# The second seven token tiles of a GNN and mixture-of-experts kernel, as one group or as groups of four and three

### Which function is being tuned?

```
x: (6250, 256), src, dst: edges; 8 experts, 256 -> 512 -> 256, two per token
xn  = layernorm(x)
xt  = (xn @ weight) as 4 heads of 64
a   = softmax over heads of leaky_relu(xt[src].attn_l + xt[dst].attn_r)   # per edge, first 6250 edges
x   = x + broadcast over heads of sum_h a[h] * xt[dst][h]
xn2 = layernorm(x)
p   = softmax(xn2 @ gate_w + gate_b); the two largest are kept as weights
out = x + sum over experts e of w[e] * (gelu(xn2 @ W1[e] + b1[e]) @ W2[e] + b2[e])
```

### Which lines change?

Group 1 (tiles 7 to 13) becomes groups 1 (tiles 7 to 10) and 2 (tiles 11 to 13), each with a level of its own, so that later groups are numbered one higher. The 28 gathers of tiles 7 to 20 are still issued in one row ahead of the first group's scatters; those of tiles 21 to 27 follow the scatters of tiles 11 to 13. In the plan each later seven has a base five slots higher, one step of `back` stands a slot earlier (15 for 16), the last group's `back` starts at slot 55 instead of 50, and the part level is counted after tile 33 instead of tile 32.

```diff
-SIZES = (7, 7, 7, 7, 7, 7, 7)
-FULL = (0, 1, 2, 3, 4)
-PART = 5
+SIZES = (7, 4, 3, 7, 7, 7, 7, 7)
+FULL = (0, 1, 2, 3, 4, 5)
+PART = 6
...
-BASES = {3: 13, 4: 23, 5: 33, 6: 43}
+BASES = {4: 18, 5: 28, 6: 38, 7: 48}
-BACK = ((7, 1, 1), (8, 2, 1), (9, 1, 0), (10, 0, 1), (12, 0, 1), (16, 1, 1), (18, 1, 0))
+BACK = ((7, 1, 1), (8, 2, 1), (9, 1, 0), (10, 0, 1), (12, 0, 1), (15, 1, 1), (18, 1, 0))
...
-FIRST_FRONT = {1: ((4, 0, 4), (5, 0, 10)), 2: ()}
-FIRST_BACK = {1: (), 2: ((10, 2, 1), (11, 1, 0), (12, 0, 1), (14, 1, 1), (15, 1, 0), (18, 1, 0)),
-              6: ((50, 1, 1), (51, 2, 1), (52, 1, 0), (53, 0, 1), (54, 1, 1), (55, 1, 0), (57, 1, 0))}
-FIRST_RANKS = {1: (8, 9), 2: (12, 18), 6: (53, 56)}
-STARVED = {7: ((2, 0, 4), (1, 1, 6)), 8: ((1, 1, 4), (2, 0, 5), (1, 1, 1), (2, 0, 5), (2, 1, 2))}
+FIRST_FRONT = {1: ((2, 0, 4), (3, 0, 10)), 2: (), 3: ()}
+FIRST_BACK = {1: (), 2: (), 3: ((10, 2, 1), (11, 1, 0), (12, 0, 1), (14, 1, 1), (15, 1, 0), (18, 1, 0)),
+              7: ((55, 1, 1), (56, 2, 1), (57, 1, 0), (58, 0, 1), (59, 1, 1), (60, 1, 0), (62, 1, 0))}
+FIRST_RANKS = {1: (5, 6), 2: (7, 8), 3: (12, 18), 7: (58, 61)}
+STARVED = {4: ((2, 0, 4), (1, 1, 6)), 5: ((1, 1, 4), (2, 0, 10)), 6: ((1, 1, 1), (3, 0, 4), (2, 1, 6)),
+           7: ((2, 1, 4), (3, 0, 10)), 8: ((2, 1, 1), (3, 1, 2))}
...
             for g in range(1, GROUPS):
-                until = START[min(GROUPS, g + 2)]
+                until = START[min(GROUPS, max(4, g + 2))] if g != 2 else issued
                 gathers(issued, until)
                 issued = until
                 scatters(g, START[g], START[g + 1])
```

More of the change, by code:

```diff
@@ L48 @@
 RANKS, ONE_HOT = 10, 17
-FIRST_FRONT = {1: ((4, 0, 4), (5, 0, 10)), 2: ()}
-FIRST_BACK = {1: (), 2: ((10, 2, 1), (11, 1, 0), (12, 0, 1), (14, 1, 1), (15, 1, 0), (18, 1, 0)),
-              6: ((50, 1, 1), (51, 2, 1), (52, 1, 0), (53, 0, 1), (54, 1, 1), (55, 1, 0), (57, 1, 0))}
-FIRST_EXPS = {1: ((4, 0, 1),), 2: ((7, 0, 1),)}
-FIRST_SQUARES = {1: ((6, 0, 7),), 2: ((8, 0, 7),)}
-FIRST_NORMS = {1: ((7, 0, 7),), 2: ((10, 2, 2), (11, 2, 1))}
-FIRST_RANKS = {1: (8, 9), 2: (12, 18), 6: (53, 56)}
-STARVED = {7: ((2, 0, 4), (1, 1, 6)), 8: ((1, 1, 4), (2, 0, 5), (1, 1, 1), (2, 0, 5), (2, 1, 2))}
+FIRST_FRONT = {1: ((2, 0, 4), (3, 0, 10)), 2: (), 3: ()}
+FIRST_BACK = {1: (), 2: (), 3: ((10, 2, 1), (11, 1, 0), (12, 0, 1), (14, 1, 1), (15, 1, 0), (18, 1, 0)),
+              7: ((55, 1, 1), (56, 2, 1), (57, 1, 0), (58, 0, 1), (59, 1, 1), (60, 1, 0), (62, 1, 0))}
+FIRST_EXPS = {1: ((2, 0, 1),), 2: ((4, 0, 1),), 3: ((6, 0, 1),)}
+FIRST_SQUARES = {1: ((3, 0, 4),), 2: ((5, 0, 3),), 3: ((7, 0, 7),)}
+FIRST_NORMS = {1: ((5, 0, 4),), 2: ((7, 0, 3),), 3: ((10, 2, 2), (11, 2, 1))}
+FIRST_RANKS = {1: (5, 6), 2: (7, 8), 3: (12, 18), 7: (58, 61)}
+STARVED = {4: ((2, 0, 4), (1, 1, 6)), 5: ((1, 1, 4), (2, 0, 10)), 6: ((1, 1, 1), (3, 0, 4), (2, 1, 6)),
+           7: ((2, 1, 4), (3, 0, 10)), 8: ((2, 1, 1), (3, 1, 2))}
 LAST_EXP, WEIGHTS = 12, 16
@@ L392, in load_x @@
         def load_x(engine, g):
-            if g:
-                engine.wait_ge(s_x2, g)
+            users = [f for f in range(g) if OWN[f] < OWN[g] + SIZES[g] and OWN[g] < OWN[f] + SIZES[f]]
+            if users:
+                engine.wait_ge(s_x2, users[-1] + 1)
             for seven, t0, t1, i in pieces_of(g):
@@ L495, in _ @@
             load_x(sp, 1)
+            load_x(sp, 2)
             sp.wait_ge(a_out, len(ITEMS))
@@ L713, in square @@
                 for i in range(n_g):
-                    if i == 3 and 1 <= g < LAST:
+                    if i == min(3, n_g - 1) and 2 <= g < LAST:
                         load_x(act, g + 1)
```

### What did one profiled run look like?

The page is one execution under the profiler, slowest core; times in us unless marked ns, Lnnn a source line. Parts: engine busy times, 40 slices in busy tenths (PEclk is TensorE's granted clock), DMA queues, the critical chain, the costliest instruction groups (busy, mean ns, idle before and its releaser), DMA issues.

```text
span 622.7 us, 13197 instructions
## 1 busy us (share of the span) xinstructions
PE 490.3 (79%) x3089; PEld 425.1 (68%) x3089; DVE 361.9 (58%) x1187; ACT 303.9 (49%) x680; POOL 312.3 (50%) x352
## 2 busy tenths in 40 slices
PE   4697999478220799997997999999999999999200
PEld 4565666258220588986886989999999999999200
DVE  1687559024683485875676657454443567776632
ACT  2473885235332666756756767644444444444000
POOL 6500008567337777377377451700000777777773
PEclk9797999769655699997997999999999999999755
DMA  7929697673516547357356362632223689998862
GB/s 250 362 79 332 185 284 221 216 239 83 165 43 212 150 145 246 118 171 232 105 196 194 121 211 85 212 102 86 69 86 111 178 239 292 271 289 258 259 202 85
DMA packets 84886, 114.97 MB, mean 185 GB/s; under 512 B 12940, under 2 KB 72788, under 8 KB 84688
## 3 DMA queue, kind: packets, MB, share of 16 engines
q1 hardware_dynamic: 49136, 54.98, 28.6%
q0 software_dynamic: 13440, 34.36, 18.6%
q10 hardware_dynamic: 22240, 24.80, 11.7%
HBM read 64.70 MB, written 49.47 MB: 183 GB/s over the span
## 4 chain that ended last, share of the span: by engine, by line
PE 43%; DVE 15%; issue 13%; POOL 11%; DMA 8%; ACT 6%; ACTq 1%; SPq 1%; POOLq 0%; DVEq 0%
POOL dispatched_rows L620 5%; PE bank L1468 5%; PE bank L1444 5%; PE bank L1469 5%; PE bank L1476 5%; PE bank L1349 5%; PE bank L1448 5%; PE bank L1445 5%; PE bank L1457 5%; PE bank L1311 3%; DMA xr<-x,edge 2%; DMA gx<-src_scores,edge 2%; DVE gx L1060 2%; DMA xin<-dispatched_rows 2%; POOL gx L634 2%
## 5 line engine op out<-in xcount | busy, mean ns | idle before, releaser
L634 POOL DMA_INDIRECT gx<-expert_rows,posi x98 | 100.7, 1028 | 108.3 <-DMA expert_rows<-yb 85.1
L620 POOL DMA_INDIRECT dispatched_rows<-gx,posi x98 | 104.9, 1070 | 87.8 <-DVE posi L1156 35.9
L1247 DVE TENSOR_TENSOR xTlo<-bank,xThi 128x256 fp32r<-128x256 f32 x105 | 44.4, 423 | 132.9 <-ACT xThi L766 131.7
L1468 PE MATMUL bank<-w2hi,hThi 128*128 x420 | 106.9, 287 | 0.9 <-DVE yb L1274 0.8
L1469 PE MATMUL bank<-w2lo,hThi 128*128 x420 | 106.0, 284 | 0.0
L1444 PE MATMUL bank<-w1hi,xThi 128*128 x210 | 95.4, 454 | 2.5 <-issue 1.1
L775 ACT ACTIVATE hb<-bank 128x512 f32<-128x512 f32 x105 | 62.8, 598 | 62.1 <-PE bank L1448 61.9
L766 ACT ACTIVATE xThi<-bank 128x256 fp32r<-128x256 f32 x105 | 40.2, 383 | 102.0 <-PE bank L1311 100.6
L1445 PE MATMUL bank<-w1lo,xThi 128*128 x210 | 85.8, 409 | 0.0
L1468 PEld LDWEIGHTS bank<-w2hi,hThi 128*128 128x128 f32 x420 | 80.8, 192 | 6.0 <-issue 1.3
L1469 PEld LDWEIGHTS bank<-w2lo,hThi 128*128 128x128 f32 x420 | 81.1, 193 | 4.9
(11 more groups left out here) (209 smaller groups left out, 783.9 us busy)
## 6 DMA issues: line engine op xcount, KB each, us to landing
xin<-dispatched_rows SPq DMA_DIRECT2D x105, 128.0 KB
expert_rows<-yb ACTq DMA_DIRECT2D x105, 128.0 KB
xa<-x SPq DMA_DIRECT2D x7, 896.0 KB, 7.5
gnn_rows<-gx ACTq DMA_DIRECT2D x7, 896.0 KB
xr<-gnn_rows SPq DMA_DIRECT2D x49, 128.0 KB, 3.8
out<-xr SPq DMA_DIRECT2D x49, 128.0 KB, 3.5
xr<-x ACTq DMA_DIRECT2D x5, 896.0 KB, 6.8
transformed_rows<-xt SPq DMA_DIRECT2D x7, 604.0 KB, 5.4
```

Source lines behind the costliest of these rows:

```text
L620: pool.indirect_dma_start(xs, bass.IndirectOffsetOnAxis(posi[:, k, i:i + 1], 0), gx[:, SLOT[k], 0:D], None, bounds_check=XS_ROWS - 1, oob_ ...
L634: pool.indirect_dma_start(gx[:, c + i * GT, 0:D].bitcast(I32), None, ys, bass.IndirectOffsetOnAxis(posi[:, k, i:i + 1], 0), bounds_check=X ...
L1468: pe.matmul(o, lhs, weights(w2hi, at, c * D, D), start=c == 0, stop=False)
```

### How fast was the old version?

| | |
|---|---|
| time, median of 3 (lowest to highest) | 621.0 us (620.56 to 621.48) |
| profiled execution: time, span | 624.38 us, 622.7 us |
| busy: TensorE, VectorE, ScalarE, GpSimd | 490.3, 361.9, 303.9, 312.3 us |
| TensorE busy from 180 to 206 us | 2.53 us |
| TensorE busy from 400 to 500 us | 100.0 us |
| chain that ended last: TensorE, VectorE, issue, GpSimd, DMA | 43%, 15%, 13%, 11%, 8% |

### What did the forecast say?

The prediction took the kernel from the expert products' restart as one chain: TensorE tile after tile, then GpSimd's 98 back-to-back gathers. Its terms, +1 - 10 + 9 + 7 = +7 us, gave 628 us, range 615 to 637.

### Faster or slower?

The kernel now needs 3.0% more time.

The changed kernel takes 641.32 us (median of 4, 638.90 to 641.97) against 621.2 us before (620.56 to 621.48): ratio 1.030, 95% interval 1.0276 to 1.0324. The profiled execution took 641.25 us with a span of 639.5 us.

A forecast was written before the change was run, and what follows sets the result against it.

The forecast's parts named there:

- The restart: At the restart of the expert products, VectorE becomes the new wait: 0 to +7 us, +1 us in the sum.
- 10 us back from two stalls: Level's last numbers one slot earlier: two TensorE stalls like that of 3.52 us go, each with a slow-clock tile: -10 us.
- The last level: Before the last level, three slots of 3.48 us less after the last group's positions make a new wait of about 9 us.
- the two tiles: At the final gathers, the combine waits for 75 tiles, not 73: 2 x 3.48 = 7 us later relative to TensorE.

### Why was the prediction wrong?

The direction was right and the size was not: 628 us was forecast, with a range up to 637, and 641.3 us was measured.

**The main cause.** The positions of the last seven tiles are published at slot 58 of a fixed plan instead of slot 53, and the plan's slots did not come earlier. The scatters behind them start at 404.87 us for 386.43. Their data reach TensorE as the first tile of the last level at 427.19 us, after an idle wait of 8.50 us that the kernel before did not have; 14 tiles later GpSimd's 98 final gathers may start, 499.52 us for 482.86, and they run back to back to the end, 639.5 for 622.7 us. The five-slot shift alone, in the kernel before with seven plain groups, took 635.74 us where the kernel before took 622.95 beside it: 12.8 us. The split kept and the shift undone took 633.12, and 627.47 us with the part level (which sets how many stored tiles the final gathers wait for) also back after tile 32: 4.5 us. Together these are 17.3 of the 18.4 us that separate the changed kernel from 622.95.

**The restart was sized too small, within its own span.** TensorE stands still while the second level of expert tiles is prepared. The forecast said that VectorE, which does all groups' arithmetic before the next level's first low part (the transposed tile less its high part), would be the new wait there, and put 0 to 7 us on it, 1 us in the sum. It was 3.96 us (206.60 to 210.56 us). The scatters that the level waits for did leave early, by 180.1 us instead of 199.1, and won nothing, because VectorE's work on tiles 14 to 20 ended at 210.42 us instead of 197.81. The split with every later slot and the part level as before cost 4.5 us in all.

**The step that failed: 10 us back from two stalls.** The forecast took off 10 us because the level's last numbers, which say which rows and which expert a tile takes, are worked out one slot earlier, so that two TensorE stalls of some 3.5 us go. The two waits, 7.2 us, did go. But with the shift undone TensorE caught up only 0.7 us from tile 7 to tile 60 (a lag of +4.17 to +3.47; with 75 tiles awaited instead of 73 it was 1.1 us, +5.18 to +4.05). In the changed kernel it caught up 3.6 us (+3.96 to +0.37), and most of that is the shift's and not the stalls': up to tile 58 it caught up 3.3 us (+3.96 to +0.69), and the shift alone, with both stalls still in place, 2.5 us (-0.40 to -2.93). So removing the stalls was worth about 1 us either way, as far as single traces tell.

In their place VectorE waited for gathered rows, 6.4 us from 215 to 400 us for 1.6 before, and 9.0 us with the shift undone. The round from one group's scatters through the next gathers, VectorE's use of them and its next positions to the next scatters took 44.4 and 43.9 us before, 43.2 and 43.0 us after, and 43.3 and 44.4 us with the shift undone. Removing a stall shortens the slots, but the round ends last, and it had about 1 us to give. The forecast looked at TensorE's stalls alone and took no account of this round.

**The last level and the two tiles: right.** Three slots less between the last positions and the last level were put at 9 us; the wait was 8.50 us and TensorE fell back 10.2 us over two tiles. The two tiles more for the final gathers were put at 7 us: with the shift undone, 75 tiles instead of 73 cost 5.7 us in time and 6.9 us in the start of the gathers. In the changed kernel they are not a price that could be saved by itself. With 73 tiles there it still took 642.07 us, because the first tile of the last level waits for the same scatters and the gathers follow 14 tiles behind it either way. Three slots of waiting and two tiles are the five slots of the shift, cut in two.

With the measured terms the sum closes on the traces: +4.0 at the restart, -3.6 up to tile 60, +10.2 at the last level and +6.1 from there to the first final gather is +16.7 us, the lag of the final gathers. Against the forecast's +1 - 10 + 9 + 7 the terms for the last level and the two tiles stand, and the other two are off by 3.0 and 6.4 us. Another 3 us to the 20.1 us between the medians is the profiled execution of before, which was that much slower than its median; what made it slower stays open, and beside the experiments the kernel before varied from 619.68 to 625.21 us.

### What carries over to other kernels?

In a statically slotted kernel, follow the *last* producer of the plan to the end before counting gains in the middle: a shift of its slots is paid there, less what the slots themselves come earlier. Five slots of 3.48 us are 17.4 us; with the shift alone the slots had come 2.9 us earlier, and the last scatters came 14.6 us later. Data that arrive early help only if every engine's program order lets them be used; here ScalarE's and VectorE's parts of the tile stood behind other work. And a stall taken away next to a loop of fixed length, such as scatter, gather and first use, was worth no more here than that loop's slack, about 1 us a round.

### What did the runs show of the hardware?

The 8.50 us wait at the last level cost 10.2 us. Of the 1.7 us more, 1.2 us is the first tile behind it, which TensorE took at its lower clock. The windows of the kernel after (us, length, busy time and instructions by engine, granted clock, DMA share, GB/s):

```profile
427.00:432.00 5.00, 4.81 (x23) 4.33 (x24) 1.45 (x3) 1.58 (x3) 0.00 (x0) 0.66 0.42 133
432.00:440.00 8.00, 8.00 (x59) 7.48 (x58) 4.07 (x9) 3.54 (x7) 0.00 (x0) 1.00 0.21 68
```

The granted clock was 0.66 on average over the first 5 us of work, that is mostly the 1.2 GHz level, and 1.00 after; the first tile took 4.72 us (428.33 to 433.05), the later ones 3.48 or 3.49. The Trainium skill, "TensorE: Matmul & The Clock Gate", section "What's actually happening", says that the clock gate lets the array run at 1.2 GHz after idleness and at 2.4 GHz after activity; this trace agrees.

The short steps of a group's arithmetic take nearly as long for three tiles as for seven. VectorE's timeline after, the same line with seven tiles' rows (two values each) and with three:

```profile
181.94 0.17 DVE L879 SCALAR_TENSOR_TENSOR ln<-ln 128x14 f32<-128x14 f32 x1
...
185.41 0.16 DVE L879 SCALAR_TENSOR_TENSOR ln_back<-ln_back 128x3 f32<-128x3 f32 x1
```

The Trainium skill, "VectorE: DVE Perf Modes", section "The TRN2 errata — SBUF-src ops pay a fixed extra latency per instruction", says that VectorE instructions which read SBUF pay a fixed extra cost each. The 0.17 us for 14 elements and 0.16 us for 3 agree with a time that is nearly all fixed; no run here tells the extra part from the rest.
